# Spreading weight casts, expert pieces and one gate diagonal over the steps of a fused scan and expert kernel

### What does this kernel compute?

```python
xn = _layernorm(x)                       # (8, 4096, 1024)
# recurrent branch: per batch item
xz = einsum('bld,ed->ble', xn, in_proj_w);  x, z = split(swapaxes(xz, 1, 2))
x = silu(dwconv(x));  z = silu(dwconv(z))
dtr, Bm, Cm = split(einsum('bdl,ed->ble', x, x_proj_w))
delta = softplus(einsum('blr,dr->bdl', dtr, dt_proj_w) + dt_proj_b)
#   h = exp(delta*A) * h + (delta*x) * B;   y = sum_n h * C + D * x    (16 states)
s = einsum('bld,ed->ble', concat([y, z]), out_proj_w)
# expert branch: 8 experts, top 2 of sigmoid scores, and one shared expert
expert_out = sum_e gate_full[e] * (gelu(xn @ W1[e] + b1[e]) @ W2[e] + b2[e])
shared = gelu(xn @ Ws1 + bs1) @ Ws2 + bs2
out = x + s * silu(expert_out + shared)
```

### What does the change do?

Three things move; no amount of work does. The casts of expert weights (numbers 2 to 17) are issued one in each of the steps 1 to 16, with two in step 15 and the shared expert's two in step 8, and each is described in runs of 2048 elements, 4 KB of bfloat16 written, in place of whole rows of 4096. The pieces of the expert branch are spread so that the fifth step of a chunk (steps 12, 20, 28 and 36) has half the share of the others. The first gate diagonal is made in step 45, behind its first scan, and no longer late in step 44.

```diff
-CAST_AT = {4: [2], 5: [3], 6: [4], 7: [5], 8: [0, 1], 9: [6, 7], 10: [8, 9], 11: [10, 11], 12: [12, 13],
-           13: [14], 14: [15], 15: [16, 17], 22: [18], 26: [19]}
+CAST_AT = {1: [2], 2: [3], 3: [4], 4: [5], 5: [6], 6: [7], 7: [8], 8: [0, 1], 9: [9], 10: [10], 11: [11],
+           12: [12], 13: [13], 14: [14], 15: [15, 16], 16: [17], 22: [18], 26: [19]}
...
+def spread_light(count, first, last):
+    share = [1 if s % 8 == 4 else 2 for s in range(first, last)]
+    where, k = {}, 0
+    for i, s in enumerate(range(first, last)):
+        upto = -(-count * sum(share[:i + 1]) // sum(share))
+        where[s] = ([k] if upto > k else [], list(range(k + 1, upto)))
+        k = upto
+    assert k == count, (k, count)
+    return where
...
-        rest = spread(NPC - 1, PIECE_FROM + 1, PIECE_TO)
+        rest = spread_light(NPC - 1, PIECE_FROM + 1, PIECE_TO)
...
# dve_gap0
             if s == 10:
                 dve_table_b(dve)
+            if s == TILE_FROM:
+                dve_dg(dve, 0)
...
# dve_gap2
-            if s == TILE_FROM - 1:
-                dve_dg(dve, 0)
...
# gp_cast, both in its out= and its in_=
-                                 "(a r) b -> r a b", a=2),
+                                 "r (a b) -> a r b", b=2048),
```

### What does the profiler show before the change?

How to read it: one execution, slowest core, us unless ns; L and a number is a source line. 1 busy time by engine, 2 the same in 40 slices (tenths; PEclk the granted TensorE clock), 3 DMA queues, 4 the chain that set the end, 5 groups by cost and what they waited for, 6 DMA issues and landing times.

```text
span 2286.5 us, 26740 instructions; the slowest of 8 cores (2234.6 to 2286.5 us)
## 1 busy us (share of the span) xinstructions
PE 1521.2 (67%) x7866; PEld 759.4 (33%) x8005; DVE 1969.5 (86%) x1287; ACT 1560.7 (68%) x2332; POOL 953.2 (42%) x357
## 2 busy tenths in 40 slices
PE   5653443345775768677778778875658787767856
PEld 3421222123433435344434435442223233222322
DVE  5778999994995997899799999997869888899896
ACT  3653544454985889788989899887465766666552
POOL 1080534810001056557577776670423332324431
PEclk9775666677887889899889999998878898878878
DMA  9895548898677233946354324631666545566543
GB/s 195 254 167 98 156 142 177 214 119 156 125 140 222 79 111 112 192 160 143 98 168 165 127 82 139 191 99 63 201 184 173 148 111 143 149 162 155 134 102 91
DMA packets 201263, 334.22 MB, mean 146 GB/s; under 512 B 100824, under 2 KB 127960, under 8 KB 193954
## 3 DMA queue, kind: packets, MB, share of 16 engines
q1 hardware_dynamic: 147282, 186.08, 28.3%
q0 software_dynamic: 37728, 117.35, 25.8%
q10 hardware_dynamic: 16112, 29.07, 3.4%
HBM read 329.88 MB, written 114.12 MB: 194 GB/s over the span
## 4 chain that ended last, share of the span: by engine, by line
PE 28%; DVE 23%; issue 19%; ACT 16%; DMA 7%; POOL 3%; SPq 1%; ACTq 1%; DVEq 1%; POOLq 0%
PE P L366 27%; DVE W L1611 12%; ACT dA L1157 6%; DVE W L1638 4%; DMA xT<-xnt_d 3%; DVE W L1655 2%; ACT yo L1181 2%; DMA w2b<-w_d,ixw 1%; ACT L1157 1%; POOL xg L1896 1%; DVE bst L1350 1%; SPq L403 1%; POOL xs_d L1889 1%; DVE delta L1618 1%; ACT xzh L1088 1%
## 5 line engine op out<-in xcount | busy, mean ns | idle before, releaser
L1611 DVE TENSOR_TENSOR_SCAN W<-dA,W 128x2055 bf16<-128x2055 f32 x256 | 1132.1, 4432 | 21.4 <-DVE W L1638 14.9
L1157 ACT ACTIVATE dA<-delta,aneg 128x512 f32<-128x512 f32 x1024 | 653.8, 711 | 162.9 <-DVE W L1611 146.9
L366 PE MATMUL P<-W,idb 128*128 128x512 bf16 x1010 | 269.3, 425 | 118.2 <-DVE W L1655 117.5
L1638 DVE TENSOR_TENSOR W<-u,Bb 128x8192 bf16<-128x8192 bf16 x64 | 282.7, 4417 | 9.0 <-DMA Bb<-bc_d 9.0
L1655 DVE TENSOR_TENSOR W<-W,Cb 128x8192 bf16<-128x8192 bf16 x64 | 283.2, 4425 | 7.8 <-DVE hcar L1648 2.0
L1896 POOL DMA_INDIRECT xg<-xs_d,ixx x78 | 269.5, 3455 | 23.8 <-issue 22.6
L1896 POOL DMA_INDIRECT y<-y_d,ixy x64 | 209.6, 3275 | 107.5 <-PE P L366 86.5
L1889 POOL DMA_INDIRECT xs_d<-xn,ixs x64 | 182.3, 2848 | 168.0 <-DVE base L1461 150.0
L366 PE MATMUL P<-wo,yzt 128*128 128x512 bf16 x939 | 236.0, 410 | 5.9 <-ACT yzt L1227 4.6
L366 PE MATMUL P<-xw,wic 128*128 128x512 bf16 (+1 forms) x944 | 211.2, 374 | 2.5 <-DMA wic<-wic_d 0.9
L366 PE MATMUL P<-w2a,hT 128*128 128x512 bf16 x517 | 140.3, 414 | 92.3 <-ACT yo L1181 82.6
(11 more groups left out here) (182 smaller groups left out, 2095.1 us busy)
## 6 DMA issues: line engine op xcount, KB each, us to landing
wic<-wic_d SPq DMA_DIRECT2D x112, 384.0 KB, 6.4
y_d<-yo ACTq DMA_DIRECT2D x55, 512.0 KB, 3.1
xf<-x SPq DMA_DIRECT2D x32, 512.0 KB, 8.9
Bb<-bc_d SPq DMA_DIRECT2D x8, 2048.0 KB, 13.2
Cb<-bc_d SPq DMA_DIRECT2D x8, 2048.0 KB, 14.2
w_d<-w_w POOLq DMA_DIRECT2D x16, 1024.0 KB, 28.1
yzt<-yz_d SPq DMA_DIRECT2D x28, 512.0 KB, 5.2
xo<-x POOLq DMA_DIRECT2D x28, 512.0 KB, 6.9
```

Of the source, the lines that this page charges most:

```text
L366: return pe.matmul(out, lhsT, rhs, start=first, stop=last, skip_group_check=True)
L1157: op = act.activation(apv(sb["dA"], ((k % 3) * 4 + m) * WS + 1, [[1, T]]), sb["delta"][:, (s % 2) * T:(s % 2 + 1) * T], AF.Exp, scale=sb[" ...
L1611: dve.tensor_tensor_scan(w, apv(sb["dA"], (k % 3) * 4 * WS, [[1, 4 * WS - 1]]), w, 0.0, ALU.mult, ALU.add).then_inc(*up("sc", k))
L1638: dve.tensor_tensor(apv(sb["W"], (s % 2) * NST * WS + 2, [[WS, NST], [1, T]]), apv(sb["u"], (s % 2) * T, [[0, NST], [1, T]]), apv(sb["Bb"] ...
```

### How long did it take before?

| what | value |
|---|---|
| median of 3 runs | 2278.7 us (2272.87 to 2290.4) |
| the profiled execution's own time | 2288.01 us |
| its span on the slowest core (core 4) | 2286.5 us |
| spans of the 8 cores | 2234.6 to 2286.5 us |
| VectorE busy | 1969.5 us (86%) |
| ScalarE busy | 1560.7 us (68%) |
| TensorE busy | 1521.2 us (67%) |
| GpSimd busy | 953.2 us (42%) |
| a cast of expert weights, issue to landing, median of 16 | 28.1 us |

### What did the forecast say?

The prediction took VectorE to set the pace in the steady stretch, its idle time there being lost time. Its terms, 22 + 5 + 12 + 6 - 12 = 33 us off 2278.7 us, gave 2246 us, range 2218 to 2280 us.

### Faster or slower?

The edit cost 10.9% of the run time.

The changed kernel took 2533.85 us (median, 2515.13 to 2545.11) against 2283.52 us for the kernel before: 1.1093 times the time, 95% interval 1.1004 to 1.1181. The prediction was 2246 us, range 2218 to 2280 us; the kernel became some 250 us slower.

A forecast was written before the change was run, and what follows sets the result against it.

The forecast's parts named there:

- second stall: Wait from 668.5 us, 19.92 us of queue issue plus 10.77 us on an xT load; predicted 5 us shorter.
- 12 us or so: Predicted time of each cast queued ahead of xT, taken from the 49.84 us wait with four casts ahead.
- strongest way to slower: Early casts delay three steps 15 us each, moved pieces lengthen others, xT still queues: 2305 us; slower by over 1% 0.08.
- first stall: Wait of 49.84 us from 489.5 us on the first piece's xT load; two casts fewer save about 22 us.
- The early casts: Three more casts in steps 1 to 3, among the scatters; charged as a cost of 12 us.
- Half the pieces in the fifth step of a chunk: Between 740 and 1620 us, VectorE's 51.2 us wait for xzh falls 17 us, 12 us net.
- The first gate diagonal: Moved by a scan, it frees 13.1 us of VectorE's wait for stores; 6 us counted, as the tile phase waits for gathers.

### Why was the prediction wrong?

**The main cause.** The new form of the weight cast moved the same megabyte with the two halves of a row as the outermost dimension, and so on 2 of the core's 16 DMA engines. With nothing else running, a cast took 42 us at 14.6% of 16 engines (2.3), and all queues together moved 25 GB/s. With only the order turned, so that the 128 rows are outermost, the kernel took 1.003 times the time of before (0.9987 to 1.0073) in place of 1.1093, and with the old form of the cast in the new schedule 1.0056 times (1.0008 to 1.0103): the whole loss is in the form of the cast. That it is the outermost size and not the shorter run is shown by three kernels. With quarters outermost (runs of 2 KB) it took 2324.4 us, at 21.6% (3.5 engines) in a cast's window; with 16 outermost (runs of 512 bytes) 2305.2 us; and with whole rows as runs but even and odd rows outermost, in the old schedule, a cast again took 48 us at 11.9% (1.9 engines) and the kernel some 65 us more. The packet records agree: in the changed kernel exactly two packets of a cast are under way for 92% of the time when it runs alone, with quarters outermost four for 74% of a stretch of 8 us, in the kernel before mostly 16. The Trainium skill, DMA: Bandwidth & Descriptors, section Why a DMA increments its semaphore by 16 and not by 1, says that the number of engines of a transfer is the largest up to 16 that divides the size of the slowest dimension (of those larger than 1) of both sides. By that rule 2, 4 and 16 outermost give 2, 4 and 16 engines; the traces agree for 2 and 4 (14.6% and 21.6% of 16), and for 16 they show only that many more than four worked at a time (6.5 on average under contention).

**How 42 us became 250.** GpSimd issues the casts, and in the changed kernel each waited for the last to land: 659.3 us at issue with no semaphore behind it, 16 casts in a row from 151.7 to 1014.5 us, 42.1 to 92.2 us each, when a step that nothing holds up takes 28.6 us. What stands behind them in GpSimd's list came late. The scatters and the load of the shared expert's first weights cost 48 us between steps 9 and 10 (TensorE waited 74.4 us for that load), of which 30 came back by step 11, where the kernel before has its own stall, and the gather of rows for the first routed piece went out at 1016.9 us and not at 693.4: step 19 began its last multiply 187 us after step 18, 158 us more than a step. The second factor is how much GpSimd can have outstanding: with even and odd rows outermost, two casts of 2 engines each ran side by side, and less than a third as much time was lost. The hold goes with the number of packets, 2064 a cast in the changed kernel: with 16 outermost, where all engines could share a cast but the packets were as many, GpSimd still stood 163.4 us ahead of casts, and with the rows outermost and 144 packets or fewer it never did. No run varied that number alone, so what limits it stays open.

**The step that failed.** The prediction read the new form of the cast only as "shorter runs that let xT in between" and credited it with 5 us at the second stall. It never asked what the order of the dimensions does to a transfer's width: its price of "12 us or so" for a cast was taken from the old form and used for the new one, where a cast took 42.1 to 92.2 us, and it had no term for GpSimd falling behind. Its strongest way to slower, early casts among the scatters, 2305 us, was another mechanism. In the kernel before, casts that ran beside other traffic landed in 10.4 us (from 600 to 628 us) and 15.5 us (629 to 657 us); the range of 2218 to 2280 us had no room for a cast three to four times as long.

**The terms of the sum,** read from the slowest core of the kernel with the rows outermost and all the rest of the change in place, whose net effect is nil. Where medians are given, they are over the eight cores of one profiled execution of each kernel.

- Fewer casts ahead of the first piece were to shorten the first stall by 22 us. It is gone, and TensorE's wait of 30.7 us for xT with it: the step from 10 to 11 took 28.6 us and not 58.5, so that the kernel went from 17 us late to 13 us early. The mechanism was right, if short by 8 us (two casts at 12 us are 24 us even by its own price).
- The second stall, between steps 15 and 16, was to lose 5 us through shorter runs; it grew by 12 (64.1 us and not 52.3). This kernel's runs had been merged, so that it can't speak on shorter ones; by the medians the step took 46 us before, 65 us here and with the old form, but 47 us with runs of 2 KB and 49 us with runs of 512 bytes: shorter runs went with no such growth, but with no gain either. Step 15 still issues two casts and step 16 another one. TensorE waited 35.0 us for xT and ScalarE 17.4 us for a store:

```profile
PE P L377 <- DMA xT<-xnt_d: 35.0, 1, 35.0
...
ACT yo L1192 <- DMA y_d<-yo: 17.4, 1, 17.4
```

- The early casts, in steps 1 to 3 among the scatters, were priced at 12 us; the kernel was 17.3 us late by step 9. VectorE waited for an input tile xf between steps 2 and 3, 21.5 us at once, where its longest wait for one had been 6.9 us. The form of the cast matters here too. By the medians at step 9, the early casts left the kernel 23 us late with the rows outermost and 22 us with the old form, 10 us with runs of 2 KB and under 1 us with runs of 512 bytes; by step 19 that last kernel was 29 us ahead of the kernel before.
- Half the pieces in the fifth step of a chunk were to bring 12 us net, by less of VectorE's wait for ScalarE's xzh. The wait in the sixth step did go, 11 us in step 21 and 9 us in step 29. But the pieces went to the other steps, and from step 20 to step 43 the kernel lost 18.4 us on balance. All five kernels with the new spread lost 11 to 16 us there by the medians, and the two with the old spread and another cast form nothing, so the loss is the spread's. In step 24 TensorE waited 24.1 us for the next window of inputs, where before the longest wait for data in that step was 10.9 us. The sum of VectorE's waits for xzh after 500 us was 121.9 us, against 123.2 before: moved, not removed.
- The first gate diagonal, moved by one scan, brought 13.5 us at step 44, where VectorE's wait of 13.1 us for the stores ahead of it vanished, and 5 of them were given back by step 63; 6 were forecast.

17 - 30 + 12 + 1 (steps 16 to 20) + 18 - 13 + 5 gives the 10 us by which that core's trace ends later, within what two chips differ. So with casts in whole rows the forecast of 33 us fails as well, above all on two terms: the second stall and the pieces.

### What carries over to other kernels?

When a diff rewrites a transfer's access pattern, read which dimension comes first and how large it is, before the length of its runs: same bytes, same destination, and 42 us alone in place of 10 to 15 us in company. Look too for patterns that can be merged, as a rearrangement may change nothing at all. And work that is moved out of one full step needs slack in another: find that in the rows before crediting the gain.

### What was not expected of the hardware?

- A transfer of 1 MB from memory to memory with a dimension of 2 outermost took 42 us with nothing beside it and 48 us beside other transfers, at 14.6% and 11.9% of 16 engines, with runs of 4 KB in the first case and 8 KB in the second.
- The number of packets says little of the length of the runs. Of the 2064 packets of a cast in the changed kernel 256 carry 4 KB each and 1808 carry 4 bytes; with 16 runs of 512 bytes there are 2064 too, of which 2048 carry data.
- The engine-time of a cast depends little on how it is spread: 14.6% of 16 engines over 42 us is 98 us, 21.6% over 31 us is 107 us with the quarters, 24.6% over 31 us is 122 us with whole rows. With 16 runs of 512 bytes it was 40.6% over 29 us, 188 us, among much other traffic; whether short runs or that traffic made it more stays open. What the form sets above all is on how many engines a cast is spread.
- A GpSimd that issues transfers can be held by the transfers themselves: it stood 659.3 us at issue with no semaphore named, and, as each engine's list is in order, scatters and gathers stood with it. In the kernel before, the same bytes cost it none of that.
- Long idle left TensorE's granted clock at 0.50 to 0.51 (1.2 GHz) in the windows where it did nothing, as from 868 to 1015 us; its steps afterwards were no longer than usual (28.6 us from step 20 to 21), so the loss is the idle time itself.
